# Stores and loads of the B and C rows issued from ScalarE's DMA queue instead of SyncE's

**Profile.** How to read it: one execution, slowest core, us unless ns; L and a number is a source line. 1 busy time by engine, 2 the same in 40 slices (tenths; PEclk the granted TensorE clock), 3 DMA queues, 4 the chain that set the end, 5 groups by cost and what they waited for, 6 DMA issues and landing times.

```text
span 247.8 us, 3115 instructions; the slowest of 8 cores (240.2 to 247.8 us)
## 1 busy us (share of the span) xinstructions
PE 195.8 (79%) x734; PEld 122.8 (50%) x734; DVE 172.7 (70%) x615; ACT 159.6 (64%) x298; POOL 154.3 (62%) x99
## 2 busy tenths in 40 slices
PE   7599999999998874999994998447965434398994
PEld 3385655554454332443453444246965321186994
DVE  2533103854483757869999974999999999995345
ACT  2522517698899967986965669989666645530540
POOL 0000002898089849999847796999999999901000
PEclk9689999999999975699998589757597955559999
DMA  5999949999289999782899723257224220000000
GB/s 112 277 300 320 300 140 268 240 284 336 70 226 282 246 303 257 141 286 79 248 260 276 288 93 127 105 148 276 87 85 157 99 85 1 0 0 5 11 3 11
DMA packets 12863, 42.33 MB, mean 171 GB/s; under 512 B 1510, under 2 KB 2102, under 8 KB 12332
## 3 DMA queue, kind: packets, MB, share of 16 engines
q1 hardware_dynamic: 12844, 42.13, 56.9%
HBM read 41.84 MB, written 0.28 MB: 170 GB/s over the span
## 4 chain that ended last, share of the span: by engine, by line
DVE 30%; PE 20%; DMA 15%; ACT 12%; issue 12%; POOL 5%; SPq 3%; POOLq 0%; ACTq 0%; DVEq 0%
DMA adj_sb<-in_adj 12%; DVE drive L734 9%; DVE HS L720 6%; PE SPARE L389 5%; DVE drive L740 5%; POOL drive L844 5%; ACT RING L591 4%; ACT L503 4%; DMA b_row<-b_rows 4%; PE SPARE L456 2%; PE HS L356 2%; SPq L314 2%; DVE prod L753 2%; PE SPARE L471 2%; DVE out_sb L818 2%
## 5 line engine op out<-in xcount | busy, mean ns | idle before, releaser
L844 POOL TENSOR_TENSOR drive<-dtu,b_row 128x768 f32<-128x768 f32 (+2 forms) x80 | 151.2, 1922 | 62.8 <-DMA b_row<-b_rows 45.2
L591 ACT ACTIVATE RING<-after,a_neg 128x512 f32<-128x512 f32 (+2 forms) x160 | 89.0, 595 | 32.1 <-DVE HS L720 24.5
L740 DVE SCALAR_TENSOR_TENSOR drive<-RING,drive 128x256 f32<-128x256 f32 (+2 forms) x96 | 49.4, 553 | 21.5 <-POOL drive L844 12.8
L356 PE MATMUL GRAPH<-adj_sb,xn 128*128 128x512 f32 (+2 forms) x128 | 49.1, 536 | 3.3 <-DMA adj_sb<-in_adj 3.3
L356 PEld LDWEIGHTS GRAPH<-adj_sb,xn 128*128 128x128 f32 x128 | 25.3, 202 | 24.5 <-issue 17.4
L389 PE MATMUL SPARE<-h_t,w_tap 128*128 128x384 f32 (+2 forms) x80 | 33.8, 579 | 2.1 <-DVE dtu L695 1.5
L734 DVE CUSTOM_DVE_ANT_0 drive<-RING,drive,faded 128x256 f32<-128x256 f32 (+1 forms) x64 | 33.0, 541 | 2.1 <-POOL faded L855 1.1
L425 PE MATMUL OWNB<-prod,consts 128*128 128x256 f32 x64 | 22.3, 492 | 15.4 <-DVE prod L753 15.4
L503 ACT ACT_TABLE_LOAD x21 | 26.9, 1283 | 10.3 <-PE SPARE L401 4.9
L720 DVE TENSOR_TENSOR_SCAN HS<-RING,state,drive 128x128 f32<-128x128 f32 x64 | 27.8, 477 | 0.1
L389 PEld LDWEIGHTS SPARE<-h_t,w_tap 128*128 128x128 f32 x80 | 16.9, 215 | 18.1 <-issue 12.3
(11 more groups left out here) (131 smaller groups left out, 208.9 us busy)
## 6 DMA issues: line engine op xcount, KB each, us to landing
adj_sb<-in_adj SPq DMA_DIRECT2D x20, 512.0 KB, 12.1
b_row<-b_rows SPq DMA_DIRECT2D x20, 512.0 KB, 4.2
adj_sb<-in_adj SPq DMA_DIRECT2D x16, 384.0 KB, 10.9
b_row<-b_rows SPq DMA_DIRECT2D x16, 384.0 KB, 5.5
w<-in_w SPq DMA_DIRECT2D x2, 1364.0 KB
c_row<-c_rows SPq DMA_DIRECT2D x2, 1024.0 KB, 6.1
xn<-in_x SPq DMA_DIRECT2D x4, 256.0 KB, 6.2
w<-in_w SPq DMA_DIRECT2D x2, 512.0 KB
```

Of the source, the lines that this page charges most:

```text
L356: pe.matmul(GRAPH_OF[k][:, 0:T], xn[:, i, :], src[:, i % PIECE[k], :], start=(i == 0), stop=(i == JT - 1))\
L591: act.activation(RING[at % RINGS][:, 0:T], after[:, b, h, 1:T + 1], ACT.Exp, scale=a_neg[:, h, n:n + 1])\
L740: dve.scalar_tensor_tensor(mine[:, 0:W], ring[:, 0:W], 1.0, mine[:, 0:W], ALU.mult, ALU.mult, accum_out=into[:, h, n:n + 1]).then_inc(S["d ...
L844: pool.tensor_tensor(drive[:, at % DRIVES, :, 0:T], dtu[:, k % 2, :, 0:T], over(rows[:, i % B_STATES[k], :].unsqueeze(1), [P, HALVES, T]), ...
```

**Timings so far.**

| what | value |
|---|---|
| time, median of 3 | 250.49 us (249.47 to 251.12) |
| profiled execution, its own time | 249.72 us |
| span of its slowest core (core 6) | 247.8 us |
| spans of the eight cores | 240.2 to 247.8 us |
| busy PE / DVE / ACT / POOL | 195.8 / 172.7 / 159.6 / 154.3 us |
| granted TensorE clock, core 6 | 0.847 |
| chain that ended last | DVE 30%, PE 20%, DMA 15%, ACT 12%, issue 12%, POOL 5% |
| moved by DMA | 42.33 MB, 171 GB/s mean |

**Reference program.**

```python
x = x + gnn(layernorm(x), adj, ...)          # x: (2048, 128)
x = x + ffn(layernorm(x), ...)               # top 2 of 8 experts, 128 -> 341 -> 128

def gnn(x, adj, ...):
    h = relu(adj @ x @ gcn_w + gcn_b)
    h = layernorm(h) * ln_g + ln_b
    xz = h @ w_in
    xc, z = xz[:, :256], xz[:, 256:]
    u = silu(causal_conv4(xc) + conv_b)
    dbc = u @ w_xp                            # 8 ranks of dt, 16 of B, 16 of C
    dt = softplus(dbc[:, :8] @ w_dt + b_dt)
    B, C = dbc[:, 8:24], dbc[:, 24:]
    # for every row t, channel c of 256 and state n of 16:
    #   hst[c, n] = exp(dt[t, c] * A[c, n]) * hst[c, n] + dt[t, c] * B[t, n] * u[t, c]
    #   y[t, c]   = sum over n of hst[c, n] * C[t, n]
    return ((y + u * D_skip) * silu(z)) @ w_out
```

**Patch.** The pieces `store_b`, `load_b`, `store_c` and `load_c` leave SyncE's list and its code, and stand word for word, with the same waits, on ScalarE. They are placed one by one among its other pieces: the stores behind `xp`, the first B loads around `soft`, the others among the decays. SyncE keeps the loads of x, adjacency, constants and weights, and the stores of the output. Nothing else is changed, buffers, sizes and semaphores included. In the diff the removed ScalarE list is cut.

```diff
@@ -70,11 +70,8 @@
 ORDER = {
     "sp": """
         load_x:0@0 load_w:1@0 load_x:1-2@0 load_adj:0-1@0 load_x:3@0 load_adj:2-3@0 load_adj:0@1 load_cst:0@0 load_adj:1-2@1
-        load_w:0@0 load_adj:3-7@1 load_adj:0-2@2 store_b:0@0 load_adj:3-4@2 load_b:0@0 load_adj:5@2 load_b:1@0
-        load_adj:6-7@2 load_b:2-3@0 load_adj:0-4@3 load_own:0@0 load_adj:5-6@3 store_b:0@1 load_b:0-3@1 load_adj:7@3
-        load_adj:0-1@4 load_b:4@1 load_adj:2-4@4 load_b:5-6@1 load_adj:5@4 load_b:7@1 store_b:0@2 load_adj:6@4 store_c:0@0
-        load_adj:7@4 load_b:0-3@2 load_c:0@0 load_b:4-5@2 store_b:0@3 load_ffn:0@0 load_b:6-7@2 load_ffn:1-3@0 load_b:0-5@3
-        load_ffn:4@0 load_b:6@3 store_b:0@4 load_b:7@3 store_c:0@1 load_c:0@1 load_b:0-7@4 store:0@0 store:0@1""",
+        load_w:0@0 load_adj:3-7@1 load_adj:0-7@2 load_adj:0-4@3 load_own:0@0 load_adj:5-7@3 load_adj:0-7@4 load_ffn:0-4@0
+        store:0@0 store:0@1""",
     "pe": """
         warm:0-2@0 conv:0@0 graph:0-15@0 graph:0@1 g:0@0 graph:1-4@1 turn:0@0 graph:5-6@1 x:0-1@0 graph:7@1 xp:0@0
         graph:8-13@1 dt:0-1@0 graph:14-15@1 graph:0-2@2 g:0@1 graph:3-15@2 turn:0@1 g:0@2 x:0-1@1 turn:0@2 xp:0@1 graph:0@3
@@ -87,16 +84,22 @@
         own.up3:4-5@1 own.down:2-5@1""",
     "act": """
         x_rows:0@0 norm_x:0-2@0 x_rows:1-2@0 norm_x:4-6@0 norm_x:8-9@0 x_rows:3@0 norm_x:12-13@0 graph_z:0@0 a_exp:0@0
-        graph_g:0@0 graph_rows:0@0 graph_h:0@0 x:0-1@0 xp:0@0 soft:0-1@0 graph_z:0@1 decay:0-1@0 graph_g:0@1 decay:2-8@0
-        graph_rows:0@1 decay:9-14@0 graph_z:0@2 graph_h:0@1 decay:15-16@0 graph_g:0@2 decay:17-21@0 graph_rows:0@2 x:0-1@1
-        graph_h:0@2 xp:0@1 soft:0-1@1 decay:22-27@0 fade:0@1 decay:28-31@0 decay:0-6@1 x:0-1@2 own.z:0@0 decay:7-15@1
-        graph_z:0@3 decay:16-20@1 graph_g:0@3 decay:21-22@1 xp:0@2 graph_rows:0@3 decay:23-24@1 soft:0@2 graph_h:0@3
-        soft:1@2 decay:25-31@1 fade:0@2 decay:0-3@2 x:0-1@3 decay:4-8@2 xp:0@3 decay:9-14@2 soft:0-1@3 decay:15-18@2
-        graph_z:0@4 decay:19-22@2 graph_g:0@4 fade:0@3 graph_rows:0@4 decay:23-26@2 graph_h:0@4 decay:27-31@2 decay:0-1@3
-        x:0-1@4 own.z:0@1 decay:2-7@3 xp:0@4 decay:8-13@3 soft:0-1@4 decay:14-16@3 own.x_turn:0@0 own.route:0@0
-        decay:17-19@3 own.silu:0@0 decay:20-23@3 own.silu:1@0 decay:24-25@3 own.top_exp:0@0 decay:26@3 own.silu:2@0 fade:0@4
-        decay:27-31@3 own.silu:3@0 decay:0-7@4 own.silu:4@0 decay:8-31@4 own.silu:5@0 own.x_turn:0@1 own.silu:0-2@1
-        own.route:0@1 own.silu:3-5@1 own.top_exp:0@1""",
+        graph_g:0@0 graph_rows:0@0 graph_h:0@0 x:0-1@0 xp:0@0 store_b:0@0 soft:0@0 load_b:0-3@0 soft:1@0 graph_z:0@1
+        decay:0-1@0 graph_g:0@1 decay:2-8@0 graph_rows:0@1 decay:9-14@0 graph_z:0@2 graph_h:0@1 decay:15-16@0 graph_g:0@2
+        decay:17-21@0 graph_rows:0@2 x:0-1@1 graph_h:0@2 xp:0@1 store_b:0@1 soft:0@1 load_b:0-1@1 soft:1@1 decay:22-23@0
+        load_b:2@1 decay:24-27@0 fade:0@1 decay:28-31@0 load_b:3@1 decay:0-3@1 load_b:4@1 decay:4-6@1 x:0-1@2 own.z:0@0
+        decay:7@1 load_b:5@1 decay:8-11@1 load_b:6@1 decay:12-15@1 load_b:7@1 graph_z:0@3 decay:16-20@1 graph_g:0@3
+        decay:21-22@1 xp:0@2 store_b:0@2 store_c:0@0 graph_rows:0@3 decay:23-24@1 soft:0@2 load_b:0-1@2 graph_h:0@3 soft:1@2
+        decay:25-27@1 load_b:2@2 decay:28-31@1 load_b:3@2 load_c:0@0 fade:0@2 decay:0-3@2 load_b:4@2 x:0-1@3 decay:4-7@2
+        load_b:5@2 decay:8@2 xp:0@3 store_b:0@3 decay:9-11@2 load_b:6@2 decay:12-14@2 soft:0-1@3 decay:15@2 load_b:7@2
+        decay:16-18@2 graph_z:0@4 decay:19@2 load_b:0@3 decay:20-22@2 graph_g:0@4 fade:0@3 graph_rows:0@4 decay:23@2
+        load_b:1@3 decay:24-26@2 graph_h:0@4 decay:27@2 load_b:2@3 decay:28-31@2 load_b:3@3 decay:0-1@3 x:0-1@4 own.z:0@1
+        decay:2-3@3 load_b:4@3 decay:4-7@3 load_b:5@3 xp:0@4 store_b:0@4 store_c:0@1 decay:8-11@3 load_b:6@3 decay:12-13@3
+        soft:0-1@4 decay:14-15@3 load_b:7@3 decay:16@3 own.x_turn:0@0 own.route:0@0 decay:17-19@3 load_b:0@4 own.silu:0@0
+        decay:20-23@3 load_b:1@4 own.silu:1@0 decay:24-25@3 own.top_exp:0@0 decay:26@3 own.silu:2@0 fade:0@4 decay:27@3
+        load_b:2@4 decay:28-31@3 load_b:3@4 load_c:0@1 own.silu:3@0 decay:0-3@4 load_b:4@4 decay:4-7@4 load_b:5@4
+        own.silu:4@0 decay:8-11@4 load_b:6@4 decay:12-15@4 load_b:7@4 decay:16-31@4 own.silu:5@0 own.x_turn:0@1
+        own.silu:0-2@1 own.route:0@1 own.silu:3-5@1 own.top_exp:0@1""",
     "dve": """
         warm:0@0 stats_x:0-1@0 nm_x:0@0 stats_x:2@0 nm_x:1-2@0 norm_x:3@0 norm_x:7@0 norm_x:10@0 stats_x:3@0 nm_x:3@0
         norm_x:11@0 norm_x:14-15@0 graph_rows:0@0 prep:0@0 graph_norm:0@0 fold:0@0 dtu:0@0 after:0@0 dtu:1@0 after:1@0
@@ -312,28 +315,6 @@
                         ko = max(c for c in range(K) if PIECES_BEFORE[c] <= old)
                         sp.wait_ge(S["pe_adj"], JT * ko + (old - PIECES_BEFORE[ko] + 1) * PIECE[ko])
                     sp.dma_start(dst, A[f"adj{k}"][:, i * PIECE[k]:(i + 1) * PIECE[k], :]).then_inc(ld_adj[at % ADJ_BUFS], 16)
-                elif what == "store_b":
-                    sp.wait_ge(S["act_xps"], k + 1)
-                    sp.dma_start(b_rows[k][:, :], xps[BC0:BC0 + NS, 0:WIDTH[k]]).then_inc(S["st_b"], 16)
-                elif what == "store_c":
-                    c = OWN[k]
-                    sp.wait_ge(S["act_xps"], c + 1)
-                    sp.dma_start(c_rows[k], xps[BC0 + NS:BC0 + 2 * NS, LEAD[c]:WIDTH[c]]).then_inc(S["st_c"], 16)
-                elif what == "load_b":
-                    at, dst = b_load(k, i)
-                    sp.wait_ge(S["st_b"], 16 * (k + 1))
-                    if at >= B_BUFS:
-                        kb = max(c for c in range(K) if B_BEFORE[c] <= at - B_BUFS)
-                        used = (at - B_BUFS - B_BEFORE[kb] + 1) * B_STATES[kb]
-                        sp.wait_ge(S["pool_drive"], drives_of("pool", kb, used))
-                        if drives_of("dve", kb, used):
-                            sp.wait_ge(S["dve_drive"], drives_of("dve", kb, used))
-                    sp.dma_start(dst, b_rows[k][i * B_STATES[k]:(i + 1) * B_STATES[k], :].partition_broadcast(P)).then_inc(ld_b[at % B_BUFS], 16)
-                elif what == "load_c":
-                    sp.wait_ge(S["st_c"], 16 * (k + 1))
-                    if k:
-                        sp.wait_ge(S["dve_prod"], PAIRS * k)
-                    sp.dma_start(c_row[:], c_rows[k].partition_broadcast(P)).then_inc(S["ld_c"], 16)
                 elif what == "store":
                     sp.wait_ge(S["dve_mix"], E * (k + 1))
                     sp.dma_start(out[k * P:(k + 1) * P, :], out_sb[:, k]).then_inc(S["ld_out"], 16)
@@ -566,6 +547,28 @@
                         scale = 1.0 if t is None else mask[0:XPS, t:t + 1]
                         ins = act.activation(xps[:, a:z], spare("xp", k)[0:XPS, a:z], ACT.Identity, scale=scale, bias=one)
                     ins.then_inc(S["act_xps"], 1)
+                elif what == "store_b":
+                    act.wait_ge(S["act_xps"], k + 1)
+                    act.dma_start(b_rows[k][:, :], xps[BC0:BC0 + NS, 0:WIDTH[k]]).then_inc(S["st_b"], 16)
+                elif what == "store_c":
+                    c = OWN[k]
+                    act.wait_ge(S["act_xps"], c + 1)
+                    act.dma_start(c_rows[k], xps[BC0 + NS:BC0 + 2 * NS, LEAD[c]:WIDTH[c]]).then_inc(S["st_c"], 16)
+                elif what == "load_b":
+                    at, dst = b_load(k, i)
+                    act.wait_ge(S["st_b"], 16 * (k + 1))
+                    if at >= B_BUFS:
+                        kb = max(c for c in range(K) if B_BEFORE[c] <= at - B_BUFS)
+                        used = (at - B_BUFS - B_BEFORE[kb] + 1) * B_STATES[kb]
+                        act.wait_ge(S["pool_drive"], drives_of("pool", kb, used))
+                        if drives_of("dve", kb, used):
+                            act.wait_ge(S["dve_drive"], drives_of("dve", kb, used))
+                    act.dma_start(dst, b_rows[k][i * B_STATES[k]:(i + 1) * B_STATES[k], :].partition_broadcast(P)).then_inc(ld_b[at % B_BUFS], 16)
+                elif what == "load_c":
+                    act.wait_ge(S["st_c"], 16 * (k + 1))
+                    if k:
+                        act.wait_ge(S["dve_prod"], PAIRS * k)
+                    act.dma_start(c_row[:], c_rows[k].partition_broadcast(P)).then_inc(S["ld_c"], 16)
                 elif what == "soft":
                     act.wait_ge(S["pe_dt"], 2 * k + i + 1)
                     table(SOFTPLUS)
```

**Outcome.** Change in run time: +5.5%.

| | before | changed |
|---|---|---|
| median (runs) | 249.77 us (6) | 264.74 us (6) |
| ratio, 95% interval | | 1.0551 (1.0496 to 1.0606) |
| profiled execution, slowest core | 249.72 us, span 247.8 (core 6) | 264.82 us, span 262.7 (core 5) |
| busy ACT / POOL / DVE | 159.6 / 154.3 / 172.7 us | 159.7 / 154.3 / 172.3 us |

A forecast was written before the change was run, and what follows sets the result against it. GpSimd's drives were taken to set the pace where the change acts, with VectorE also full later. 250.5 - 3.3 + 0.8 = 248.0 us, less perhaps 0.2 for adjacency loads, gave 247.8 us, range 243.8 to 253.3.

The forecast's parts named there:

- the sentence on SyncE's queue: On SyncE's queue, adjacency loads no longer held by B's waits give perhaps 0.2 us more, making 247.8 us.
- The gain that was forecast: GpSimd's wait for the B load issued at 79.54 us: its own queue lands it early enough, saving 3.3 us.
- GpSimd was full from there on: After that wait GpSimd has no slack (14.71 of 15 us busy from 92 to 107), so the saving reaches the end.
- The charge for ScalarE: Issues on ScalarE, at chunk starts between softplus and first decay: about 1 us, partly hidden later, 0.8 us charged in all.
- the first B load was counted as nothing: First chunk: this load may land earlier, but TensorE's graph work sets the pace, so no gain is counted.
- The rival named in the prediction: ScalarE loads wait for GpSimd's buffers or the store, holding decays: about 253.5 us; slower by over 1% had chance 0.25.

**Why the prediction was wrong.**

The forecast was 247.8 us, 1% faster, with a range of 243.8 to 253.3; the kernel took 264.74 us, 5.5% slower.

**The main cause, which the prediction left out of its sum: the FFN weight loads come early.** In the kernel before they stood on SyncE behind B loads, and so behind those loads' waits for GpSimd; on one core they went out from 109.9 to 143.6 us. The change takes those waits out of SyncE's list, SyncE runs free, and on the same core it issues all 4092 KB from 93 us on, just ahead of the third chunk's B store. The store's piece of the chain becomes 8.49 us, GpSimd waits 10.29 us for B there, and the C load takes 12.46 us. With the weights alone held back to the semaphores that they had stood behind, the kernel took 252.63 us: the ratio fell from 1.0551 to 1.0114, which is 79% of the loss ((5.51 - 1.14) / 5.51), and the store's piece fell to 1.53 us. The medians over the cores agree: GpSimd's last piece came 13.1 us later than before in the changed kernel, and 3.4 us later with the weights held back. The other way round, the old kernel with only these weights moved forward, and nothing issued from ScalarE, took 265.92 us (1.0599), all of it lost at the third chunk, which started 15.7 us late. TensorE's clock is no rival: the mean granted clock of the slowest core was 0.847 before and 0.831 changed, but 0.856 in a kernel with the same early weights and one late B load moved, which took 263.36 us.

**The step that failed** was the sentence on SyncE's queue: that loads "no longer held by B's waits give perhaps 0.2" us. It asked what SyncE's free queue gives to the adjacency loads, and did not ask what stands behind them in its list and what those transfers then collide with. The diff showed it: `load_ffn:0-4@0` directly behind `load_adj:0-7@4`, where B loads had stood between. What it let go early cost 4.4 of the 5.5 points.

**The gain that was forecast was there, at about half its size.** 3.3 us were taken off for GpSimd's wait for a B load in the second chunk, and were to pass to the end in full because GpSimd was full from there on. In the kernel before every core had such waits there, 1.84 to 4.27 us, and with the weights held back they were gone but for 0.72 us on one core. But the time did not pass on in full: at the end of the second chunk GpSimd then waited 2.5 us for VectorE in the median of the cores, against 0.5 before, and the stretch from the second to the third chunk took 33.7 us against 35.4, a gain of 1.7 us. A queue of its own was also not enough for it. With the adjacency loads held back as well, four of the eight cores waited 1.96 to 4.35 us for a B load again, and the kernel took 256.22 us (1.0263 against 1.0114). So adjacency loads that run ahead, which the prediction gave 0.2 us, are worth about 1.5 points; the two intervals (1.004 to 1.0189, 1.019 to 1.0335) only just part.

**The charge for ScalarE was sized wrongly, and put in the wrong chunk.** 0.8 us were charged for issues, at 0.32 us each, and the first B load was counted as nothing, because TensorE's graph work was said to set the pace there. (The change moves nine other transfers and not seven, five B stores, two C stores and two C loads, so 45 issues at 0.32 us are 14.4 us; that alters nothing.) An issue did cost 0.327 us in the median, but what counted was the place in the list. In the first chunk the B loads stood behind the first softplus, which waits 3.88 us for TensorE in every kernel with that order, so on core 5 the first was issued 3.87 us behind its store, where SyncE had issued it 1.47 us behind. All kernels with that order start the second chunk 4.4 to 5.0 us late, in the median of the cores. With the loads ahead of the softplus (and the weights held) it starts 1.0 us late instead of 4.4, the third chunk starts 1.2 us early, and the ratio is 1.0023 (0.9953 to 1.0093): the same as before. By the starts of the chunks this is the second cause; in the times it is 0.9 points, between runs of two occasions whose intervals overlap.

**The rival named in the prediction** was decays held behind ScalarE's waits, 253.5 us (its own terms, 4 and 2 us less 3.3, add up to 253.2). Such a stop is in the trace, 4.88 us at the third chunk, but it is not the cause: with the two loads moved behind the second softplus the kernel took 263.52 us (1.0569), and GpSimd still waited 10.40 us.

On the two queues, the Trainium skill, page "DMA: Bandwidth & Descriptors", section "Issuing engines are not separate DMA queues", says that DMAs begun by different engines run on the same 16 DMA engines and interleave. The runs agree: a store of 24 KB on ScalarE's queue had a piece of 8.49 us beside the weights and of 1.53 us without them, and B loads still came sooner than on one queue (median waits of 9.5 against 18.3 us).

What stays open: with the weights held and the first loads moved, the fourth chunk still starts 0.8 us later than before although the third starts 1.2 us earlier. The trace shows a new wait of 2.0 to 3.0 us for one B load of the third chunk on five of the eight cores; no run isolates its cause. Nor was the early C load separated from the B loads of the third chunk.

**What to carry to other kernels.**

A wait in a queue's list paces everything that stands behind it. When transfers with waits are moved to another queue, write down what stood behind them, when it will now be issued, and which small, urgent transfer is due just then; if bulk loads are not needed yet, give them the wait explicitly. On an engine that also computes, a load is issued only after whatever stands ahead of it, so put it right behind the wait that it really needs, and price its place and not only the 0.33 us of an issue.

**What the runs showed of the hardware.**

A queue of one's own is no protection: a 24 KB store took over five times as long (8.49 against 1.53 us) when 4092 KB had just been issued on the other queue and the DMA engines' busy share was 1.01. It does give a share: with the weights early in both, GpSimd waited 9.5 us in the median with two queues and 18.3 us with one. An issue takes the same on ScalarE's queue as on SyncE's (327 and 320 ns in the median), but single ones took up to 1.76 us, and four of them in the first chunk took ScalarE 4.0 us (2.20 and 1.76) on core 5.
